# Attention stage: residual add and row statistics spread over two chunks, the rotary radius moved to another chunk of VectorE

### What is the reference?

```python
def _rotary(x, xa, rh_w, rh_b):
    ...
    per_step = (xa @ rh_w + rh_b)[..., 0]
    radius = jnp.clip(per_step / 100.0, 0.5, 2.0)
    fr = radius[:, :, None] * jnp.cos(freqs)[None]
    fi = radius[:, :, None] * jnp.sin(freqs)[None]
    ...
q = (_ln(x, qn_w, qn_b) @ q_w + q_b).reshape(b, c, HEAD, HD).transpose(0, 2, 1, 3)
q = _rotary(q, x, rh_w, rh_b)
k = _rotary(k, x, rh_w, rh_b)
qn = _ln(q, ln_w, ln_b)
kn = _ln(k, ln_w, ln_b)
scores = jnp.einsum('bhqd,bhkd->bhqk', qn, kn) / np.sqrt(HD).astype(np.float32)
attn = jax.nn.softmax(scores, axis=-1)
a = jnp.einsum('bhqk,bhkd->bhqd', attn, v)
a = a.transpose(0, 2, 1, 3).reshape(b, c, dims)
return a @ out_w + out_b
...
x = x + _L0_attn_ref(_layernorm(x, axis=-1), ...)
```

### Which lines change?

VectorE's `add_output` is cut in two: the residual add and `bn_stats` follow chunk 14, the `bn_aggr` and the copy to the statistics follow chunk 15, where all of it stood. VectorE's three radius operations go from the head of `variance` (chunk 13) into `radius_term`, behind chunk 8. GpSimd's two radius operations go from the end of its step to between its cosine product and its sum of the two products.

```diff
@@ GpSimd step
                                        ).then_inc(cos_done, 1)
+                    radius_term(b, 1 - u)
                     wait(pool, cos_done, b + 1)
                     wait(pool, centred_ready, b)
                     wait(pool, sin_ready, b + 1)
                     pool.tensor_tensor(y[:, :, :], by_cos[:, :, :], by_sin[:, :, :], ALU.add).then_inc(rope_ready, 1)
                 if maxima_:
                     third_part(i + 1, 0)
-                if project_:
-                    radius_term(i + 3, 1 - u)
@@ VectorE
-            def add_output(b):
-                fin.count = b * FIN_LINKS
+            def add_output(b, part):
+                fin.count = b * FIN_LINKS + part
+                if part == 1:
+                    dve.memset(fence[:, :], 0.0)
+                    for t in range(BT):
+                        last = dve.bn_aggr(bn_new[:, t, :], bn_raw[:, t, :])
+                    fin.link(last)
+                    fin.link(dve.tensor_scalar(core.stats[:, bass.ds(b * BT, BT), :], bn_new[:, :, :], 0.0, None,
+                                               ALU.add))
+                    return
                 wait(dve, out_psum, b + 1)
...
                 fin.link(last)
-                dve.memset(fence[:, :], 0.0)
-                for t in range(BT):
-                    last = dve.bn_aggr(bn_new[:, t, :], bn_raw[:, t, :])
-                fin.link(last)
-                fin.link(dve.tensor_scalar(core.stats[:, bass.ds(b * BT, BT), :], bn_new[:, :, :], 0.0, None, ALU.add))
...
+            def radius_term(b):
+                prep.count = b * PREP_LINKS
+                wait(dve, radius_ready, 2 * (b + 1))
+                wait(dve, spread_ready, b)
+                prep.link(dve.tensor_scalar(radius[:, :], radius[:, :], 0.5, 2.0, ALU.max, ALU.min))
+                prep.link(dve.scalar_tensor_tensor(eps_r[:, :], radius[:, :], 1.0 / HEAD_EPS, radius[:, :], ALU.mult,
+                                                   ALU.mult))
+                prep.link(dve.reciprocal(eps_r[:, :], eps_r[:, :]))
+
             def head_totals(b):
-                prep.count = b * PREP_LINKS
...
             def variance(b):
-                wait(dve, radius_ready, 2 * (b + 1))
-                prep.link(dve.tensor_scalar(radius[:, :], radius[:, :], 0.5, 2.0, ALU.max, ALU.min))
-                prep.link(dve.scalar_tensor_tensor(eps_r[:, :], radius[:, :], 1.0 / HEAD_EPS, radius[:, :], ALU.mult,
-                                                   ALU.mult))
-                prep.link(dve.reciprocal(eps_r[:, :], eps_r[:, :]))
                 wait(dve, square_ready, b + 1)
...
+                    if project_ and c == 8:
+                        radius_term(i + 3)
                     if project_ and c == 10:
                         head_totals(i + 3)
...
-                    if finish and c == 15:
-                        add_output(i - 1)
+                    if finish and c in (14, 15):
+                        add_output(i - 1, c - 14)
```

### Where does the old version spend its time?

One profiled execution on the slowest core, in us unless ns is written; L12 is line 12 of the kernel. 1 busy time (PEld: TensorE's weight loads), 2 busy tenths in 40 slices (PEclk: granted clock), 3 DMA queues, 4 the chain that ended last, 5 costly groups with the idle time before them and its releaser, 6 DMA issues. The chain is left out here.

```text
span 3094.5 us, 55209 instructions
## 1 busy us (share of the span) xinstructions
PE 2137.9 (69%) x14046; PEld 1470.5 (48%) x14053; DVE 1969.8 (64%) x5649; ACT 1135.5 (37%) x2153; POOL 1523.5 (49%) x1687
## 2 busy tenths in 40 slices
PE   3184688888889528537999990088884389999800
PEld 1173244444444226436888870033333278878700
DVE  7764688888887576593334663378898923346632
ACT  3121477777777412213444440011111144444400
POOL 0010334334332001077777777566661777777674
PEclk9597799999999769758999995589996589999955
DMA  2900233333332000214555551100002155555513
GB/s 68 326 0 4 63 85 76 74 81 76 74 81 65 12 0 0 85 45 132 166 168 165 169 152 55 39 0 0 0 0 87 49 149 169 166 157 168 142 52 86
DMA packets 336803, 269.88 MB, mean 87 GB/s; under 512 B 42380, under 2 KB 310354, under 8 KB 336210
## 3 DMA queue, kind: packets, MB, share of 16 engines
q1 hardware_dynamic: 202578, 151.46, 17.4%
q0 software_dynamic: 32768, 67.17, 6.9%
q10 hardware_dynamic: 101376, 50.34, 6.7%
HBM read 141.22 MB, written 125.83 MB: 86 GB/s over the span
## 5 line engine op out<-in xcount | busy, mean ns | idle before, releaser
L1164 DVE TENSOR_REDUCE att_maxima<-all_psum 128x2 f32<-128x512 f32 x512 | 337.3, 680 | 73.7 <-PE all_psum L828 58.4
L957 ACT ACTIVATE att_exps<-all_psum 128x512 f32<-128x512 f32 x512 | 298.0, 591 | 113.9 <-PE all_psum L817 110.1
L1344 POOL DMA_INDIRECT slots_x<-moe_b_x_scaled,moe_b_pos x256 | 256.3, 1001 | 140.6 <-issue 77.7
L1344 POOL DMA_INDIRECT slots_x<-moe_a_x_scaled,moe_a_pos x256 | 255.6, 999 | 127.7 <-issue 77.7
L1355 POOL DMA_INDIRECT moe_b_gathered<-slots_y,moe_b_pos x256 | 247.5, 967 | 87.5 <-issue 79.0
L1355 POOL DMA_INDIRECT moe_a_gathered<-slots_y,moe_a_pos x256 | 247.6, 967 | 83.8 <-issue 80.6
L828 PE MATMUL all_psum<-att_k_stack,att_q_stack 128*128 128x256 bf16 x1024 | 201.1, 279 | 64.8 <-DVE att_maxima L1164 56.0
L1681 DVE TENSOR_SCALAR moe_b_lin<-all_psum 128x512 f32<-128x512 f32 x96 | 66.4, 692 | 247.4 <-ACT moe_b_act_glu L1519 247.0
L1681 DVE TENSOR_SCALAR moe_a_lin<-all_psum 128x512 f32<-128x512 f32 x96 | 66.4, 691 | 247.4 <-ACT moe_a_act_glu L1519 247.0
L817 PE MATMUL all_psum<-att_q_stack,att_k_stack 128*128 128x256 bf16 x1024 | 195.6, 274 | 3.4 <-DMA att_q_stack<-att_maxima_parts 2.6
L1429 PE MATMUL all_psum<-moe_a_w,moe_a_slot_x_T 128*128 x768 | 185.0, 384 | 0.0
(11 more groups left out here) (498 smaller groups left out, 5337.6 us busy)
## 6 DMA issues: line engine op xcount, KB each, us to landing
slots_x<-zeros SPq DMA_DIRECT2D x48, 512.0 KB, 6.9
moe_a_slot_x<-slots_x SPq DMA_DIRECT2D x96, 256.0 KB
slots_y<-moe_a_slot_y ACTq DMA_DIRECT2D x96, 256.0 KB
moe_b_slot_x<-slots_x SPq DMA_DIRECT2D x96, 256.0 KB
slots_y<-moe_b_slot_y ACTq DMA_DIRECT2D x96, 256.0 KB
att_k_stack<-att_parts SPq DMA_DIRECT2D x192, 96.0 KB
att_parts<-att_qk_parts SPq DMA_DIRECT2D x64, 192.0 KB, 2.1
att_q_stack<-att_parts SPq DMA_DIRECT2D x128, 64.0 KB
```

What stands on the lines that cost most here:

```text
L957: act.activation(probs[:, c % RING, :], bank[B_ATT[c % 2]], ACT.Exp, scale=float(1.0 / np.sqrt(DH))).then_inc(exp_ready, 1)
L1164: dve.tensor_reduce(maxima[:, qt, CH * pair:CH * (pair + 1)], bank[B_MAX[c % 2]].rearrange("p (h k) -> p h k", h=CH), AXX, ALU.max).then_i ...
L1344: pool.indirect_dma_start(out=slots_x, out_offset=bass.IndirectOffsetOnAxis(ap=pos[:, t, k:k + 1], axis=0), in_=xs_all[:, t, :], in_offset ...
```

### How fast was the old version?

| | before |
|---|---|
| median of 3 runs | 3095.97 us |
| the profiled execution: time, span | 3096.28 us, 3094.5 us |
| 700 to 740 us, busy of 40 us: TensorE | 34.85 us |
| VectorE | 35.45 us |
| ScalarE | 28.93 us |
| GpSimd | 14.88 us |
| granted TensorE clock in that stretch | 1.00 |
| VectorE's maxima reductions there (L1164, x31) | 20.4 us, 680 ns each; idle before them 4.0 us |

### What did the forecast say?

Two engines alternate as the bound of a step of about 20.9 us, VectorE from rotation to head scaling. Losses of 0.3 to 0.4 us times about 30 steady batches, 9 to 12 us, gave 3105 us, range 3096 to 3114 us.

### What happened to the run time?

Change in run time: +1.0%.

| | before | after |
|---|---|---|
| median | 3097.13 us (4 runs) | 3127.51 us (4 runs, 3125.79 to 3131.57) |
| ratio, 95% interval | | 1.0102 (1.0084 to 1.0119) |
| the profiled execution: time, span | 3096.28 us, 3094.5 us | 3131.57 us, 3129.8 us |
| 700 to 740 us, busy: TensorE, VectorE | 34.85, 35.45 us | 33.25, 35.24 us |
| ScalarE, GpSimd there | 28.93, 14.88 us | 28.56, 14.48 us |

The account below looks back on a forecast made before the run.

Parts of the forecast that it names:

- Chunk 8 is empty of side work, not of time; VectorE bounds the stretch from the rotation to the next head scaling: Chunk 7's rotation to head scaling after next chunk 0: VectorE works back to back; TensorE waits 0.86 us before chunk 13.
- The radius operations only change place, 0.58 us as before: VectorE's three radius operations, 0.58 us with gaps, go from behind chunk 13 to behind chunk 8; no work leaves the path.
- GpSimd's own two radius operations fit where it waits for the sine product: On GpSimd, the two moved radius operations fit into its existing wait for the sine product; no size given.
- A maxima reduction behind a waited-for result starts 0.19 us after it; 0.17 us net for each of two such places: Maxima reductions behind the radius reciprocal and bn_stats start late: 0.17 us net for each, 0.3 us per batch.
- VectorE reaches chunk 14 some 0.1 us before TensorE has it: Chunks 13 to 14: TensorE needs 2.27 us plus 0.4 us; VectorE without the radius arrives about 0.1 us sooner and waits.
- The strongest way to the other side: the spread tail feeds the engines more evenly and takes some 0.3 us a batch off TensorE's waits: Tail over two chunks feeds chunk 0 and ScalarE's last exponentials evenly: 0.3 us per batch, 3087 us; faster by over 0.2%: 0.12.

### Why was the prediction wrong?

The prediction said slower by 0.3%, 3105 us with a range of 3096 to 3114 us; the kernel takes 3127.51 us, slower by 1.02% (0.84 to 1.19%). The direction was right, the size a third of what it is.

**The main cause is a hold between two engines.** The VectorE operation that clips the radius, on 128x2 numbers, was moved to a moment at which GpSimd adds the two rotation products (1.27 us on 128x512 float32). It waits until that sum has ended: 0.94 us in place of 0.16 us, in each of 32 batches, which is 25.2 us of the 30.4 by these lengths and 23.1 us by the traces of the kernels with the radius behind chunk 8 and behind chunk 12. With half of the sum left out the operation took 0.40 us and the kernel 3110.3 us; with the radius four chunks later, where GpSimd is idle, 0.16 us and 3103.2 us. One such operation added to the kernel before at that place, with nothing moved, took 0.94 us and made it 0.76% slower; a `tensor_reduce` there took 0.14 us and cost nothing measurable, and the `tensor_scalar` where GpSimd is idle took 0.16 us and cost at most 0.18%.

The Trainium skill, SBUF — State Buffer, "Who interferes with whom", states the rule: VectorE's second pair of SBUF ports is GpSimd's only one, and "Whoever issues first gets the shared pair for the whole instruction", and the other one is blocked until then. It says that `tensor_scalar` can contend, since it can run in a mode that uses both ports, when its operands meet the conditions for that. It says that an operation with two SBUF inputs contends with a GpSimd instruction that reads SBUF, and that `tensor_reduce` on trn2 never contends. The runs agree: `tensor_scalar` took 0.94 us beside the sum and `tensor_reduce` 0.14 us, and the first half of the sine product, which has two SBUF inputs, took 1.01 us beside GpSimd's cosine product where the second took 0.41 us alone. That the thing shared is a port is the word of the Trainium skill; the runs show the wait, its length and the two forms.

The steps of the prediction:

- *Chunk 8 is empty of side work, not of time; VectorE bounds the stretch from the rotation to the next head scaling.* Right. What was added to VectorE there came out in TensorE: its maxima matmuls (those that feed VectorE's reductions) waited 79.7 us for VectorE, 23.7 us more than before, with a new 1.43 us before chunk 11. The 0.58 us that the radius no longer takes behind chunk 13 came back before chunk 2, where TensorE's wait fell from 0.78 to 0.24 us in one step and from 1.16 to 0.60 us in the next.
- *The radius operations only change place, 0.58 us as before.* Wrong, the step that failed. Durations were carried over from a place where GpSimd was idle to one where it works. From the start of the first to the end of the third they now take 1.33 us (701.12 to 702.45). The trace of before held the warning: the two halves of the sine product have one size, yet the first took 1.01 us beside GpSimd's cosine product and the second 0.41 us alone, and the copy to the statistics took 0.32 us beside GpSimd's copy and takes 0.17 us without it. The products in the kernel before, GpSimd's first:

```profile
702.18 1.09 POOL L786 TENSOR_TENSOR att_by_cos<-att_projected,att_cos 128x512 f32<-128x512 f32 x1 [0.73 <-ACT att_projected L963]
```

```profile
702.54 1.01 DVE L1124 TENSOR_TENSOR att_by_sin<-att_projected,att_sin 128x256 f32<-128x256 f32 x1
703.47 0.41 DVE L1125 TENSOR_TENSOR att_by_sin<-att_projected,att_sin 128x256 f32<-128x256 f32 x1
```

- *GpSimd's own two radius operations fit where it waits for the sine product.* Right. Its sum starts 0.17 us after the sine product's end (700.59 to 700.76), where it was 0.18 us before (703.88 to 704.06).
- *A maxima reduction behind a waited-for result starts 0.19 us after it; 0.17 us net for each of two such places.* The pause is there, 0.19 us both times, but only in the 24 batches that run in the program's hardware loop; the prediction took about 30. For the radius the size held: with the radius behind chunk 12 all that is left of the change costs 5.6 us (1.9 to 8.1), where 0.17 us in 24 batches is 4.1 us. For the split it did not: the split alone took the kernel to 0.9999 of its time (0.9990 to 1.0009). The term left out what the statistics copy gains, 0.15 us, by coming after GpSimd's copies. So this term was at most half of what the prediction put.
- *VectorE reaches chunk 14 some 0.1 us before TensorE has it.* Too large, and the rows of the kernel before did not give it. Without the 0.58 us VectorE would have reached chunk 14 at 710.84 us instead of 711.42, and TensorE had it at 710.83 (710.43 + 0.4). After the change TensorE takes its 2.26 us between chunks 13 and 14 (706.27 to 708.53). Chunk 14's reduction starts at 708.97 us, 0.05 us before the variance ends (709.02), where it started 0.10 us before that end without the change (711.42, 711.52): 0.05 us were lost. Two pauses of 0.17 us and this 0.1 us are also 0.44 us and not the 0.3 to 0.4 us of the sum.
- *The strongest way to the other side: the spread tail feeds the engines more evenly and takes some 0.3 us a batch off TensorE's waits.* With the split alone TensorE's maxima matmuls waited 50.6 us for VectorE instead of 56.0 us, 0.17 us a batch, but the time did not move.

Taken together: 25.2 us by the hold and 5.6 us by the rest of the change are 30.8 us, against 30.4 us measured (26 to 37). The fit is closer than the noise allows to expect. The 5.6 us come from a kernel with the radius at another chunk, so that they add up in this way is an assumption.

### What carries over to other kernels?

Before moving a VectorE operation, look at what GpSimd runs at the new moment, not only at whether VectorE's list is short there: a `tensor_scalar` of two numbers per partition cost as much as was left of GpSimd's sum. Where a small operation must stand beside GpSimd, a form that ran undisturbed in the trace (here `tensor_reduce`, 0.14 us) or another moment (here chunk 12, 0.16 us) avoids it. Operations of one form and size with two durations in a trace are the sign to look for, and the ends point to the holder: for operations of two and four numbers per partition they lay 0.02 to 0.03 us behind the end of the other engine's operation, for half a sine product (256 numbers, 0.41 us alone) 0.28 us (703.55 against 703.27).

### What did the runs show of the hardware that was not expected?

- The smallest operation is held in full. One of 128x2 float32 took 0.94 us beside a 1.27 us sum and 0.40 us beside a 0.73 us one, each time until 0.02 to 0.03 us after the sum's end.
- It works the other way too, most likely by the same cause, which was not tested for this direction: GpSimd's first radius operation, alone 0.18 us, takes 0.37 us where VectorE's sine product runs (699.93 to 700.30 us, the product's first half ending at 700.26). Over all batches, before and after:

```profile
L748 POOL TENSOR_TENSOR att_radius<-att_projected,att_radius_factor x32: 180/181/193, 319.7 to 959.2; 128x2 f32<-128x2 f32 x32
```

```profile
L748 POOL TENSOR_TENSOR att_radius<-att_projected,att_radius_factor x32: 367/372/380, 319.0 to 984.8; 128x2 f32<-128x2 f32 x32
```

- The operation that starts second is the one that waits. In the first batch of the kernel before, VectorE's first half of the sine product started 0.13 us ahead of GpSimd's cosine product and took 0.43 us; its second half started behind the product's start and took 1.48 us, until 0.29 us after the product's end. GpSimd's product, second to start, took 1.41 us, its longest over all batches (1.09 to 1.41). In the batch at 702 us, shown further up, GpSimd's product started first, and VectorE's first half waited.

```profile
316.54 0.43 DVE L1124 TENSOR_TENSOR att_by_sin<-att_projected,att_sin 128x256 f32<-128x256 f32 x1 [5.20 <-ACT att_projected L963]
316.67 1.41 POOL L786 TENSOR_TENSOR att_by_cos<-att_projected,att_cos 128x512 f32<-128x512 f32 x1 [7.31 <-ACT att_projected L963]
316.89 1.48 DVE L1125 TENSOR_TENSOR att_by_sin<-att_projected,att_sin 128x256 f32<-128x256 f32 x1
```

- `tensor_reduce` is not touched: VectorE's head totals and GpSimd's subtraction both ran from 704.67 us for 0.66 us. VectorE's reduction of the head squares, of the same shape, took 0.67 us while GpSimd rested (707.93 us), and GpSimd's subtractions took 657 to 693 ns in all 64 cases of the kernel before.
